# Graph network on one core: column tiles in every group, sources given as 16-bit byte addresses, and a second column tile in two groups of eight

## The chip, the cores and the metric

The kernel runs on one core of one Trainium2 chip. The metric is the device time in microseconds of one execution on that core. Before the change it is 5900.3 us, the median of 3 runs (5895.19 to 5903.73).

## The reference

There are N = 12,500 nodes with 64 features in x and E = 200,000 edges, sorted by their target dst. All is float32.

```python
# outer network, D = 64
h = relu(layernorm(x))
for W, b in ((W1, b1), (W2, b2)):          # two graph convolutions, self loops added
    u = h @ W
    h = relu(segment_sum(u[src] * dinv[src] * dinv[dst], dst) + b)   # dinv = deg ** -0.5
x = x + h
# edge network, H = 128
h = relu(layernorm(x))
e = relu(concat(h[src], h[dst]) @ EW1 + eb1) @ EW2 + eb2
x = x + segment_sum(e, dst) / max(count(dst), 1)
```

## The kernel before, in words

The edges are cut into G = 196 groups of 1,024, and a group into GT = 8 tiles of 128 edges, one edge to a partition. The last group has 3 tiles. Since the edges are sorted, the targets of a group lie in a window of 128 nodes; its first node is the group's base. There are four passes over the groups: "deg" counts the edges of each node, "conv1" and "conv2" are the convolutions, "edge" is the edge network. In a convolution the rows of all nodes, scaled by dinv, stand as a table in HBM (u_tab, 64 floats a row). For each group

- GpSimd (POOL) gathers one row per edge from the table, with one indirect DMA per tile (gather_group, L508, under for_groups), into one of 8 slots of gath. It waits for slot_ready, which VectorE raises when it has copied the indices of the group eight ahead (stage, L725).
- VectorE (DVE) builds a one-hot matrix of the group's targets (make_onehot, L714), one group ahead.
- TensorE (PE) multiplies the gathered rows by the one-hot matrix (sum_group, L1194), eight tiles summed into one PSUM window of 64 x 128.
- VectorE adds this window to acc at the group's base (add_window, L722; the base is loaded into a register by load_base, L359).

acc is a tile of 128 partitions x 12,800 floats that holds features on partitions and nodes along the free dimension. In the convolutions its lower 64 partitions hold the sums and its upper 64 hold u_cols, a copy of the table, transposed (start_from_own, L998 and L999).

**Column tiles.** In every second group (COL_SLOTS = 1, 3, 5, 7 of each round of eight) the last tile is not gathered. Its 128 rows are copied as columns of u_cols instead: a list of its 128 sources is fetched by a DMA of SP (load_columns, L422) into the first partition of hidden. Then for each source a register is loaded and a column of 64 x 1 floats is copied into cols (copy_columns, L334 to L342), the first BY_DVE = 64 of them by VectorE (L340) and the other 64 by ScalarE (L1005, the call is handed to copy_columns as a function). The registers are loaded 32 at a time (L328), and each engine does 32 copies in each group, so that one column tile is ready for every second group; column_steps places these half tiles two or three groups ahead of their use. TensorE turns the 64 x 128 tile around (turn_columns, L1211, placed behind the sum of the group before), ScalarE moves it from PSUM to col_rows (L1013), and sum_group takes col_rows as its eighth tile. TensorE's turn waits for both copyists (cols_by_dve, cols_by_act), the copyists wait for the buffer's earlier turn (cols_turned) and for the list (col_idx_loaded). So 97 of the 1,563 tiles of a pass are column tiles.

**Order of the work.** for_groups runs rounds of eight groups as a hardware loop and unrolls the last ones. Every engine has its own list; there is no planner. Since the nodes come in order, chunks of 512 nodes are finished while the pass still runs: after certain places of a round, ScalarE copies finished sums (stage_chunk, L989), TensorE multiplies them by the next weights (L1177), VectorE scales them (L777, L787) and SP stores the next table (store_table). In conv2 ScalarE also normalises rows (L960) and copies transposed ones (L1032, L1044, L1045). The queue of SP carries the index lists and these stores in one order.

At the front, the sources arrive as integers, ScalarE turns them into floats (L943), TensorE transposes them and ScalarE writes them to src_col (L947). POOL's first work that waits for the stores of the targets is a memset (L528).

Of the kernel before, what the change touches and what calls it, by code (L numbers as in the profile page):

```python
# [6 lines left out]
BF16 = mybir.dt.bfloat16  # L7
I32 = mybir.dt.int32
# [4 lines left out]
P = 128  # L13
EPS = 1e-5
W = 128
# [13 lines left out]
COL_TILE = GT - 1  # L29
COL_SLOTS = (1, 3, 5, 7)  # L30
COL_BUFS = 4
BY_DVE = P // 2
# [4 lines left out]
def gnn_program(nc, x, src, dst, w1, b1, w2, b2, ew1, eb1, ew2, eb2, out):  # L37
# [25 lines left out]
    COLS_EACH = len([g for g in range(G - 1) if g % SLOTS in COL_SLOTS])  # L63
    assert AHEAD < N // CN and CB * H == 512 and MAIN + SLOTS < G
    assert COL_SLOTS == tuple(range(1, SLOTS, 2)) and (G - 1) % 2 == 1 and COL_BUFS == len(COL_SLOTS)
# [6 lines left out]
    base_row = nc.dram_tensor("group_bases", (G,), I32, kind="Internal").ap()  # L72
    extra_row = nc.dram_tensor("group_extra_windows", (G,), F32, kind="Internal").ap()
# [5 lines left out]
    def has_columns(p, g, s):  # L79

        return p in CONVS and s in COL_SLOTS and not (isinstance(g, int) and g >= G - 1)

    def pool_tiles(p, g, s):

        return COL_TILE if has_columns(p, g, s) else tiles(g)

    def pool_count(p, g, s):

        each = 16 * (COL_TILE if p in CONVS and s in COL_SLOTS else GT)
        return uses(g, s, SLOTS) * each + 16 * pool_tiles(p, g, s)  # L90

    def column_use(p, g, s):

        return (CONVS.index(p) * COLS_EACH + uses(g, s, SLOTS) * len(COL_SLOTS) + COL_SLOTS.index(s))

    def index_loads(p, g, s):

        first, j = CONVS.index(p) * COLS_EACH, COL_SLOTS.index(s)
        k = (first + j) % 2
        return len([v for v in range(first + j) if v % 2 == k]) + uses(g, s, SLOTS) * (len(COL_SLOTS) // 2)  # L100

    def column_buffer(p, s, n):

        return (CONVS.index(p) * COLS_EACH + COL_SLOTS.index(s)) % n
# [5 lines left out]
    with ExitStack() as ctx:  # L110
# [6 lines left out]

        x_sb = sb("x_sb", [P, NB, D])
        t_sb = sb("t_sb", [P, NB, D])
        acc = sb("acc", [P, NP])  # L120
# [52 lines left out]
        w1_sb, w2_sb = sb("w1_sb", [D, D]), sb("w2_sb", [D, D])  # L173
        wab_sb, wself_sb = sb("wab_sb", [D, 2, H]), sb("wself_sb", [D, H])
# [7 lines left out]
        ps_iota = ps_a[:, :, W:2 * W]  # L182

# [160 lines left out]
        def column_steps(eng, copy, p, start, n, copied):  # L344

            half = n // 2
            copy_columns(eng, copy, p, COL_SLOTS[0], COL_SLOTS[0], start, half, copied, False)
            copy_columns(eng, copy, p, COL_SLOTS[0], COL_SLOTS[0], start + half, half, copied, True)
# [20 lines left out]
        def _(sp):  # L369
# [35 lines left out]

            for c in range(0, CHUNKS, TABLE_PIECE):
# [8 lines left out]
            def load_columns(p):  # L415
                def body(g, s):
# [7 lines left out]
                return body  # L424

            for_groups(sp, load_columns("conv1"), {SLOTS - 1: lambda c, g: store_table(c, 0)})
# [16 lines left out]
            for_groups(sp, load_columns("conv2"), {3: lambda c, g: store_source(c, 0, a_stored_early)}, BEHIND + 1)  # L443
            late_lists(sp, store_sources)
            store_chunk(b_tab, b_rows, b_copied, b_stored)
            for what, value in stored_chunks(b_stored, range(CHUNKS)) + [(rel_stored, 32)]:
                sp.wait_ge(what, value)
# [32 lines left out]
        def _(pool):  # L480
# [46 lines left out]
            pool.wait_ge(rel_stored, 32)  # L527
# [25 lines left out]
        def _(dve):  # L553
# [71 lines left out]
            dve.wait_ge(src_turned, 1)  # L625
            dve.tensor_scalar(lo_i, rel_i, U - 1, None, ALU.bitwise_and)
# [26 lines left out]
            dve.sem_inc(cols_by_dve, 2)  # L653
# [64 lines left out]
            def add_window(p, g, k, rows):  # L718
                dve.wait_ge(summed[p], g + 1)
                dve.wait_ge(added[p], g + 2)  # L720
                window = acc[0:rows, bass.ds(load_base(dve, g) * U, W)]
                dve.tensor_tensor(window, ps_a[0:rows, k, 0:W], window, ALU.add).then_inc(added[p], 1)  # L722
# [9 lines left out]
            def sweep_sums(p, rows, messages=None):  # L732
# [5 lines left out]
                def body(g, n, j):  # L738
# [10 lines left out]
                    window = acc[0:rows, bass.ds(far_base(dve, g, j) * U, W)]  # L749
                    dve.tensor_tensor(window, ps_a[0:rows, 0, 0:W], window, ALU.add).then_inc(s["added"], 1)  # L750
# [4 lines left out]
            def conv_sums(p, chunk=None):  # L755
# [7 lines left out]
                def body(g, s):  # L763
                    if not (isinstance(g, int) and g + 1 >= G):
                        make_onehot(p, g + 1, (s + 1) % 2)
                    add_window(p, g, s % 2, D)
# [3 lines left out]
                sweep_sums(p, D)  # L770
# [22 lines left out]
            dve.wait_ge(weights_loaded, 16 * 9)  # L793
# [102 lines left out]
            def edge_group(g, s):  # L896
# [3 lines left out]
                add_window("edge", g, s % 2, H)  # L900
# [27 lines left out]
            sweep_sums("edge", H, sweep_messages)  # L928
# [5 lines left out]
        def _(act):  # L934
            for t, d in ((w1_sb[:, :], w1), (w2_sb[:, :], w2), (ew2_sb[:, :], ew2),
                         (wab_sb[:, :, :], ew1.rearrange("(k d) f -> d k f", k=2)),
                         (b1_bc[:, :], b1.partition_broadcast(P)), (b2_bc[:, :], b2.partition_broadcast(P)),
                         (eb2_bc[:, :], eb2.partition_broadcast(P)), (eb1_bc[:, :], eb1.partition_broadcast(P)),
                         (eb1_col[:, :], eb1.rearrange("(p a) -> p a", a=1))):
# [3 lines left out]
            act.activation(src_f[0:R, :], src_i[0:R, :], ACT.Copy).then_inc(src_ready, 1)  # L943
            act.wait_ge(src_turned, 1)
# [22 lines left out]
            act.sem_inc(cols_by_act, 2)  # L967
# [391 lines left out]
```

## Time and profile before

| | |
|---|---|
| median of 3 runs | 5900.3 us |
| profiled execution | 5900.17 us |
| its span, first to last instruction | 5898.0 us |
| GpSimd (POOL) busy | 4322.1 us, 73% |
| VectorE (DVE) busy | 3081.0 us, 52% |
| TensorE (PE) busy | 2881.7 us, 49% |
| ScalarE (ACT) busy | 1876.9 us, 32% |

The profile is of one execution. "Busy" counts an engine's own instructions; register operations, register loads, waits and the issuing of DMAs by SP are the sequencer's and not counted. A group row gives busy time, the mean duration of one instruction, and the idle time of the engine before it with what ended it; "issue" means that nothing in the profile was waited for. A duration runs to the acknowledgement of the last write, so that neighbours on an engine overlap, and the distance from start to start is shorter than the duration.

### The profile page before, as it was taken

To read this page: it belongs to the slowest core of one execution; us is meant where nothing else is said; L and a number is where in the kernel's file an instruction comes from. 1 tells how busy PE (TensorE), PEld (TensorE's weight loads), DVE (VectorE), ACT (ScalarE), POOL (GpSimd) and SP (SyncE) were. 2 spreads that over 40 slices of the span, in tenths; PEclk is the share of its full clock that TensorE was granted. 3 is DMA by queue.
4 is the path that set the end of the run, shared out by engine and by line. 5 is a ranking of instruction groups with operands and counts; after the bars stand their busy time and mean duration, and the time that the engine had idled before them with its cause. 6 is when DMAs were issued, how large, how long until landed. Compare 5 with 4: busy or idle time off the path is not lost.

```text
span 5898.0 us, 107243 instructions
## 1 busy us (share of the span) xinstructions
PE 2881.7 (49%) x15680; PEld 2618.7 (44%) x15681; DVE 3081.0 (52%) x15584; ACT 1876.9 (32%) x13351; POOL 4322.1 (73%) x4612
## 2 busy tenths in 40 slices
PE   4444444444444444444444444486555555555555
PEld 4333333333333343333333334365555555555555
DVE  5566666666666376666666666634333333333333
ACT  3544333344433444444444444411111111111111
POOL 2677777777777677777777777757777777777776
PEclk9656666555555555555555555568877888777777
DMA  2211111111111111111111111133332333333332
GB/s 43 46 29 30 30 29 29 30 30 30 30 29 29 28 28 31 31 31 31 31 31 31 31 31 31 31 98 94 85 86 85 86 85 86 85 85 86 85 86 78
DMA packets 281164, 297.88 MB, mean 51 GB/s; under 512 B 131968, under 2 KB 183112, under 8 KB 280220
## 3 DMA queue, kind: packets, MB, share of 16 engines
q0 software_dynamic: 143840, 198.80, 13.8%
q1 hardware_dynamic: 135504, 93.23, 5.7%
q14 instruction: 626, 5.13, 0.3%
q8 instruction: 26, 0.43, 0.0%
q10 hardware_dynamic: 1168, 0.30, 0.0%
HBM read 267.94 MB, written 24.07 MB: 50 GB/s over the span
## 4 chain that ended last, share of the span: by engine, by line
POOL 72%; issue 24%; DVE 1%; DVEq 1%; PE 1%; POOLq 1%; DMA 0%; SPq 0%; ACT 0%; ACTq 0%
POOL gath L508 72%; DVEq L359 1%; POOLq L514 0%; PE ps_z L1167 0%; DVE onehot L587 0%; DMA conv_table<-t_sb 0%; PE ps_a L1194 0%; DVE onehot_t L647 0%; POOLq L515 0%; PE ps_z L1150 0%; DVE t_sb L707 0%; DVE hi_hot L635 0%; POOLq L275 0%; PE ps_e L1253 0%; DMA gath<-in_dst 0%
## 5 line engine op out<-in xcount | busy, mean ns | idle before, releaser
L508 POOL DMA_INDIRECT gath<-conv_table,idx x2932 | 2772.3, 946 | 942.9 <-issue 892.7
L1194 PE MATMUL ps_a<-onehot,gath 128*64 128x128 f32 x5864 | 1336.6, 421 | 1969.5 <-DMA gath<-conv_table,idx 1916.0
L1194 PEld LDWEIGHTS ps_a<-onehot,gath 128*64 128x64 f32 x5864 | 1193.6, 226 | 2070.9 <-issue 1884.2
L340 DVE COPY hidden<-acc 64x1 f32 x12416 | 1578.5, 150 | 924.5 <-issue 924.5
L508 POOL DMA_INDIRECT gath<-source_table,idx x1563 | 1519.2, 972 | 509.9 <-issue 475.8
L1005 ACT ACTIVATE hidden<-acc 64x1 f32 x12416 | 1376.2, 198 | 798.1 <-issue 798.1
L1303 PE MATMUL ps_e<-b_win,onehot_t 128*128 128x128 f32 x3126 | 664.0, 399 | 829.0 <-DVE onehot_t L865 829.0
L1303 PEld LDWEIGHTS ps_e<-b_win,onehot_t 128*128 128x128 f32 x3126 | 619.1, 304 | 866.1 <-issue 470.4
L877 DVE TENSOR_TENSOR hidden<-ps_e,gath 128x1024 f32<-128x1024 f32 x196 | 239.3, 1221 | 1264.3 <-DMA gath<-source_table,idx 1248.4
L714 DVE TENSOR_TENSOR onehot<-ps_a,rel_col 128x1024 f32<-128x1024 f32 x588 | 715.4, 1217 | 137.2 <-issue 131.6
L1093 ACT ACTIVATE hidden<-hidden 128x1024 f32<-128x1024 f32 x196 | 206.6, 1054 | 1696.6 <-DVE hidden L877 1696.6
L1194 PE MATMUL ps_a<-onehot,hidden 128*128 128x128 f32 x3126 | 443.9, 303 | 1.9 <-ACT hidden L1093 1.9
L1194 PEld LDWEIGHTS ps_a<-onehot,hidden 128*128 128x128 f32 x3126 | 435.8, 223 | 2.7 <-ACT hidden L1093 2.7
L1013 ACT ACTIVATE b_win<-ps_e 128x64 f32<-128x64 f32 x194 | 42.8, 221 | 1090.9 <-PE ps_e L1211 1090.9
L722 DVE TENSOR_TENSOR acc<-ps_a,acc 64x128 f32 (+1 forms) x588 | 164.5, 280 | 290.9 <-PE ps_a L1194 245.5
L865 DVE TENSOR_SCALAR onehot_t<-rel_bc,pidx 128x1024 f32<-128x1024 bf16 x196 | 149.0, 760 | 17.8 <-issue 9.0
L1194 PE MATMUL ps_a<-onehot,b_win 128*64 128x128 f32 x388 | 119.1, 409 | 0.0
L725 DVE COPY idx<-src_col 128x8 int32 (+1 forms) x588 | 103.7, 179 | 12.8 <-DMA conv_table<-t_sb 12.8
L1211 PE MATMUL ps_e<-ident,hidden 64*128 64x64 f32 x194 | 67.2, 347 | 45.0 <-DVE hidden L340 44.9
L1194 PEld LDWEIGHTS ps_a<-onehot,b_win 128*64 128x64 f32 x388 | 84.7, 227 | 0.0
L1211 PEld LDWEIGHTS ps_e<-ident,hidden 64*128 64x128 f32 x194 | 33.5, 173 | 107.3 <-issue 107.3
L538 POOL TENSOR_TENSOR gath<-deg_stage,gath 8x16 f32 x98 | 20.6, 210 | 76.5 <-ACT deg_stage L976 48.6
(130 smaller groups left out, 1177.1 us busy)
## 6 DMA issues: line engine op xcount, KB each, us to landing
rel_bc<-relative_targets_bf SPq DMA_DIRECT2D x196, 256.0 KB
gath<-conv_table,idx POOLq DMA_INDIRECT x2932, 2.4
gath<-source_table,idx POOLq DMA_INDIRECT x1563, 2.5
b_win<-target_table SPq DMA_DIRECT2D x196, 64.0 KB
source_table<-onehot_t SPq DMA_DIRECT2D x25, 256.0 KB, 2.4
target_table<-hidden SPq DMA_DIRECT2D x25, 256.0 KB, 2.4
conv_table<-t_sb SPq DMA_DIRECT2D x5, 640.0 KB, 7.9
conv_table<-t_sb SPq DMA_DIRECT2D x25, 128.0 KB
```

The costliest lines, as they stand in the source:

```text
L340: last = copy(cols[:, b, first + j:first + j + 1], u_cols[:, bass.ds(node, 1)])
L508: pool.indirect_dma_start(out=gath[:, s, c, 0:width], out_offset=None, in_=table, in_offset=bass.IndirectOffsetOnAxis(ap=idx[:, s, c:c + 1 ...
L714: dve.tensor_tensor(onehot[:, k, 0:n, :], ps_iota[:, k, :].unsqueeze(1).to_broadcast([P, n, W]), rel_col[:, bass.ds(g * GT, n)].unsqueeze( ...
L722: dve.tensor_tensor(window, ps_a[0:rows, k, 0:W], window, ALU.add).then_inc(added[p], 1)
L725: dve.tensor_copy(idx[:, s, :], src_col[:, bass.ds(g * GT, GT)]).then_inc(slot_ready[p], 1)
L865: dve.tensor_scalar(onehot_t[:, k, :], rel_bc[:, k, :], pidx[:, 0:1], None, ALU.is_equal).then_inc(onehot_t_ready, 1)
L877: dve.tensor_tensor(hidden[:, k, 0:n, :], ps_e[:, k, 0:n * H].rearrange("p (c f) -> p c f", f=H), gath[:, s, 0:n, :], ALU.add).then_inc(me ...
L1005: columns = column_steps(act, lambda out, col: act.activation(out, col, ACT.Copy), p, BY_DVE, P - BY_DVE, cols_by_act)
L1093: act.activation(rows, rows, ACT.Relu).then_inc(hidden_ready, 1)
L1194: last = pe.matmul(ps_a[0:lhs.shape[1], k, 0:W], lhs, onehot[:, k, c, :], start=(c == 0), stop=(c == n - 1))
L1211: pe.transpose(ps_e[:, column_buffer(p, s, 2), 0:D], cols[:, column_buffer(p, s, COL_BUFS), :], ident[D:2 * D, D:2 * D]).then_inc(cols_tur ...
L1303: last = pe.matmul(ps_e[:, k, c * H:(c + 1) * H], onehot_t[:, k, c * P:(c + 1) * P], b_win[:, k, :], start=True, stop=True)
```

## The change

- Every group but the last one has a column tile, its eighth. The groups at places 2 and 6 of each round of eight have two, their seventh and eighth (COL_FIRST names the first column tile of each place).
- The lists of sources hold 16-bit byte addresses into u_cols. ScalarE computes them once at the front, 4 x source + U_BASE, and SP stores them in HBM (addr_row); SP then fetches the lists of four groups with one DMA.
- A copy moves four bytes (uint8) from the address in the register. copy_columns does a whole tile, or two, at one place, three groups ahead. VectorE copies 48 columns of a tile, ScalarE 80; registers are loaded 32 at a time (48 = 32 + 16, 80 = 32 + 32 + 16).
- u_cols lies in the lower 64 partitions of acc and the sums in the upper 64. For this, the weights are kept in both halves (three more weight loads in ScalarE's queue), and the products that read acc use the upper half.
- acc is placed first in SBUF, and the scratch memory for GpSimd's DMA descriptors is set to 8192 bytes.

```diff
-COL_TILE = GT - 1
-COL_SLOTS = (1, 3, 5, 7)
+COL_FIRST = (7, 7, 6, 7, 7, 7, 6, 7)
+COL_MOST = 2
 COL_BUFS = 4
-BY_DVE = P // 2
+COL_AHEAD = 3
+HALF = SLOTS // 2
+BY_DVE = 48
+VALUES = 32
...
-        u_cols = acc[D:2 * D, :]
-        cols = hidden[D:2 * D, 0, 0:COL_BUFS, :]
-        col_idx = hidden[0:1, 1, 0:2, :].bitcast(I32)
-        col_rows = b_win[:, :, 0:D]
+        u_cols, sums, h_cols = acc[0:D, :], acc[D:2 * D, :], acc[D:2 * D, :]
+        u_bytes = u_cols.bitcast(U8)
+        U_BASE = nc.lookup_mloc(acc).addr
+        assert U_BASE + 4 * NP <= 1 << 16
+        cols = hidden[0:D, 0, :, :].rearrange("p (b t) e -> p b t e", t=COL_MOST)
+        col_idx = hidden[0:1, 1, :, :].rearrange("a c f -> a (c f)").bitcast(U16).rearrange(
+            "a (h s t e) -> a h s t e", h=2, s=HALF, t=COL_MOST)
+        col_rows = b_win[:, :, :].rearrange("p k (t d) -> p k t d", d=D)
...
-        def load_values(eng, row):
+        def load_addresses(eng, row):
+
             _, values = nc.values_load_multi_w_load_instructions(
-                row, engines=[eng.engine], min_val=0, max_val=N - 1,
+                row, engines=[eng.engine], min_val=U_BASE, max_val=U_BASE + 4 * (N - 1),
                 skip_runtime_bounds_check_because="sources are nodes, at most N - 1")
-            return values
-
-        def copy_columns(eng, copy, p, g, s, first, n, copied, whole):
-
-            u, k, b = column_use(p, g, s), column_buffer(p, s, 2), column_buffer(p, s, COL_BUFS)
-            eng.wait_ge(col_idx_loaded[k], index_loads(p, g, s) * 16 + 16)
-            eng.wait_ge(cols_turned, u + 1)
+            return [nc.s_assert_within(v - U_BASE, 0, 4 * (N - 1), skip_runtime_bounds_check_because=
+                                       "sources are nodes, at most N - 1") for v in values]
+
+        def copy_columns(eng, copy, p, g, s, first, end, copied):
+
+            half = index_half(p, s)
+            eng.wait_ge(col_idx_loaded[half % 2], (half // 2 + uses(g, s, SLOTS)) * 16 + 16)
+            eng.wait_ge(cols_turned, column_use(p, g) + 1)
             eng.sem_inc(any_turn, 1)
-            for j, node in enumerate(load_values(eng, col_idx[0:1, k, first:first + n])):
-                last = copy(cols[:, b, first + j:first + j + 1], u_cols[:, bass.ds(node, 1)])
-            if whole:
-                last.then_inc(copied, 1)
+            for t in range(COL_FIRST[s] - (GT - COL_MOST), COL_MOST):
+                out = cols[:, column_buffer(p, s, COL_BUFS), t, :].bitcast(U8)
+                for e in range(first, end, VALUES):
+                    row = col_idx[0:1, half % 2, s % HALF, t, e:min(e + VALUES, end)]
+                    for j, node in enumerate(load_addresses(eng, row)):
+                        last = copy(out[:, 4 * (e + j):4 * (e + j) + 4], u_bytes[:, bass.ds(node, 4)])
+            last.then_inc(copied, 1)
...
             def step(g, s):
-                part = s % 2
-                ahead = 3 - part
-                g, s = g + ahead, (s + ahead) % SLOTS
-                if not isinstance(g, int) or g < G - 1:
-                    copy_columns(eng, copy, p, g, s, start + part * half, half, copied, part == 1)
+                if has_columns(p, g + COL_AHEAD):
+                    copy_columns(eng, copy, p, g + COL_AHEAD, (s + COL_AHEAD) % SLOTS, first, end, copied)
             return step
...
+            sp.wait_ge(src_ready, 2)
+            sp.dma_start(addr_row.rearrange("(r k) e -> r (k e)", k=2), addr_rows[0:R, :]).then_inc(rel_stored, 16)
...
                 def body(g, s):
-                    if not has_columns(p, g, s):
+                    if s % HALF:
                         return
-                    u, k = column_use(p, g, s), column_buffer(p, s, 2)
-                    sp.wait_ge(cols_by_dve, u + 1)
-                    sp.wait_ge(cols_by_act, u + 1)
-                    sp.dma_start(col_idx[0:1, k, :], src[bass.ds(g * GE + COL_TILE * P, P)].rearrange(
-                        "(a n) -> a n", a=1)).then_inc(col_idx_loaded[k], 16)
+                    half = index_half(p, s) % 2
+                    sp.wait_ge(cols_by_dve, g + consumed + 1)
+                    sp.wait_ge(cols_by_act, g + consumed + 1)
+                    sp.dma_start(col_idx[0:1, half], addr_row[bass.ds(g, HALF), (GT - COL_MOST) * P:].rearrange(
+                        "s (t e) -> s t e", t=COL_MOST).unsqueeze(0)).then_inc(col_idx_loaded[half], 16)
...
-            pool.wait_ge(rel_stored, 32)
+            pool.wait_ge(rel_stored, 48)
...
+            dve.wait_ge(src_ready, 2)
...
+            act.activation(addr_rows[0:R, :], src_i[0:R, :], ACT.Copy, scale=4.0, bias=float(U_BASE)
+                           ).then_inc(src_ready, 1)
...
-                    if has_columns(p, g + 1, (s + 1) % SLOTS):
-                        turn_columns(p, g + 1, (s + 1) % SLOTS)
+                    turn_columns(p, g + 1, (s + 1) % SLOTS)
+                turn_columns(p, 0, 0)
...
-    nc = bacc.Bacc("TRN2", target_bir_lowering=False, num_devices=1)
+    nc = bacc.Bacc("TRN2", target_bir_lowering=False, num_devices=1, dynamic_dma_scratch_size=8192)
```

## Rows read from the trace of the kernel before

**Rows 1.** The page: engines' busy times, the chain, and two groups of instructions.

```profile
PE 2881.7 (49%) x15680; PEld 2618.7 (44%) x15681; DVE 3081.0 (52%) x15584; ACT 1876.9 (32%) x13351; POOL 4322.1 (73%) x4612
...
POOL 72%; issue 24%; DVE 1%; DVEq 1%; PE 1%; POOLq 1%; DMA 0%; SPq 0%; ACT 0%; ACTq 0%
...
L508 POOL DMA_INDIRECT gath<-conv_table,idx x2932 | 2772.3, 946 | 942.9 <-issue 892.7
L1194 PE MATMUL ps_a<-onehot,gath 128*64 128x128 f32 x5864 | 1336.6, 421 | 1969.5 <-DMA gath<-conv_table,idx 1916.0
```

**Rows 2.** Windows of the three passes: length, then busy us (count) of each engine.

```profile
169.00:2000.00 1831.00, 771.31 (x3424) 687.49 (x3425) 1123.11 (x6896) 737.37 (x6349) 1384.56 (x1465) 0.60 0.13 29
2019.00:3851.00 1832.00, 822.72 (x3732) 718.34 (x3731) 1160.90 (x7160) 819.54 (x6549) 1385.48 (x1465) 0.59 0.13 31
3886.00:5882.00 1996.00, 1162.69 (x6639) 1106.52 (x6639) 683.70 (x1080) 237.04 (x242) 1519.24 (x1563) 0.78 0.32 88
```

**Rows 3.** Timeline of 11 us in conv1: start, length, engine, line, count, idle before.

```profile
1008.76 1.22 DVE L714 TENSOR_TENSOR onehot<-ps_a,rel_col 128x1024 f32<-128x1024 f32 x1 [2.86 <-issue]
...
1011.01 3.51 ACT L1005 ACTIVATE hidden<-acc 64x1 f32 x32 [2.08 <-issue]
...
1012.25 4.07 DVE L340 COPY hidden<-acc 64x1 f32 x32 [1.99 <-issue]
...
1018.15 0.28 DVE L722 TENSOR_TENSOR acc<-ps_a,acc 64x128 f32 x1 [0.60 <-issue]
```

**Rows 4.** Register loads by line: count, ns min/median/max; L328 loads 32, L359 one.

```profile
L328 ACTq TENSOR_LOAD <-hidden x388: 1937/1964/2258, 182.6 to 3822.2; - x194
L328 DVEq TENSOR_LOAD <-hidden x388: 2095/2100/2135, 182.7 to 3825.3; - x194
...
L359 DVEq TENSOR_LOAD <-base_sb x686: 298/315/636, 44.5 to 5886.3; - x172
```

**Rows 5.** The register operation ahead of each column copy, same columns.

```profile
L1005 ACTq FUSED_REGOPS  x12416: 46/46/52, 184.8 to 3827.8; - x198
...
L340 DVEq FUSED_REGOPS  x12416: 57/57/65, 184.9 to 3831.4; - x198
```

**Rows 6.** Eight L960 in a row between the passes: timeline, then ns min/median/max.

```profile
3871.67 2.76 ACT L960 ACTIVATE t_sb<-x_sb,shift,rstd 128x64 f32<-128x64 f32 x8 [0.65 <-DVE shift L602]
...
L960 ACT ACTIVATE t_sb<-x_sb,shift,rstd x7: 424/424/439, 3871.7 to 3873.7; 128x64 f32<-128x64 f32 x7
```

**Rows 7.** Groups of ScalarE, 169 to 3851 us: busy us, mean ns, idle before.

```profile
L1005 ACT ACTIVATE hidden<-acc 64x1 f32 x12416 | 1376.2, 198 | 798.1 <-issue 798.1
L1013 ACT ACTIVATE b_win<-ps_e 128x64 f32<-128x64 f32 x194 | 42.8, 221 | 1090.9 <-PE ps_e L1211 1090.9
...
L998 ACT ACTIVATE acc<-ps_e 64x512 f32 (+1 forms) x36 | 21.3, 591 | 33.5 <-PE ps_e L1158 31.8
```

**Rows 8.** Timeline of VectorE at the start of conv2.

```profile
2018.31 0.68 DVE L725 COPY idx<-src_col 128x8 int32<-128x8 int32 x8 [2.12 <-DMA conv_table<-t_sb]
```

**Rows 9.** Timeline of ScalarE in conv2, chunk work ahead of a burst.

```profile
2222.63 1.43 ACT L960 ACTIVATE chunk_sums<-x_sb,shift,rstd 128x64 f32 x4 [2.11 <-DVE shift L602]
2223.97 0.20 ACT L1013 ACTIVATE b_win<-ps_e 128x64 f32<-128x64 f32 x1
```

**Rows 10.** ScalarE's register load behind them, ns and start.

```profile
L328 ACTq TENSOR_LOAD <-hidden x1: 1954/1954/1954, 2223.6 to 2223.6; - x1
```

**Rows 11.** Timeline of the front.

```profile
26.30 1.91 ACT L943 ACTIVATE gath<-gath 98x2048 f32<-98x2048 int32 x1 [18.86 <-DMA gath<-in_src]
...
31.17 1.49 ACT L947 ACTIVATE src_col<-ps_a 128x392 int32<-128x392 f32 x2 [2.96 <-PE ps_z L1116]
...
37.99 2.10 POOL L528 MEMSET gath<- 8x1600 f32 x1 [29.42 <-DMA relative_targets_bf<-rel_rows_b]
...
42.85 0.26 POOL L538 TENSOR_TENSOR gath<-deg_stage,gath 8x16 f32 x1 [2.76 <-ACT deg_stage L976]
```

**Rows 12.** DMA issues: KB each, median us from issue to landing.

```profile
gath<-conv_table,idx POOLq DMA_INDIRECT x2932, 2.4
```

More of the change, by code:

```diff
@@ L77, in tiles, with has_columns, column_use, index_half @@
         return LAST_TILES if isinstance(g, int) and g == G - 1 else GT
-    def has_columns(p, g, s):
-        return p in CONVS and s in COL_SLOTS and not (isinstance(g, int) and g >= G - 1)
+    def has_columns(p, g):
+        return p in CONVS and not (isinstance(g, int) and g >= G - 1)
     def pool_tiles(p, g, s):
-        return COL_TILE if has_columns(p, g, s) else tiles(g)
+        return COL_FIRST[s] if has_columns(p, g) else tiles(g)
     def pool_count(p, g, s):
-        each = 16 * (COL_TILE if p in CONVS and s in COL_SLOTS else GT)
+        each = 16 * (COL_FIRST[s] if p in CONVS else GT)
         return uses(g, s, SLOTS) * each + 16 * pool_tiles(p, g, s)
[L92 to L100, printed above, removed]
+    def column_use(p, g):
+        return CONVS.index(p) * (G - 1) + g
     def column_buffer(p, s, n):
-        return (CONVS.index(p) * COLS_EACH + COL_SLOTS.index(s)) % n
+        return (CONVS.index(p) * (G - 1) + s) % n
+    def index_half(p, s):
+        return CONVS.index(p) * HALVES + s // HALF
     def uses(g, s, ring):
@@ L356, in column_steps @@
+        def column_steps(eng, copy, p, first, end, copied):
+            for g in range(COL_AHEAD):
+                copy_columns(eng, copy, p, g, g, first, end, copied)
+            def step(g, s):
+                if has_columns(p, g + COL_AHEAD):
+                    copy_columns(eng, copy, p, g + COL_AHEAD, (s + COL_AHEAD) % SLOTS, first, end, copied)
             return step
@@ L442, in store_sources @@
                     store_source(c, c % 2, a_stored[when][c % 2])
-            for_groups(sp, load_columns("conv2"), {3: lambda c, g: store_source(c, 0, a_stored_early)}, BEHIND + 1)
+            for_groups(sp, load_columns("conv2"), {HALF - 1: lambda c, g: store_source(c, 0, a_stored_early)}, BEHIND + 1)
             late_lists(sp, store_sources)
             store_chunk(b_tab, b_rows, b_copied, b_stored)
-            for what, value in stored_chunks(b_stored, range(CHUNKS)) + [(rel_stored, 32)]:
+            for what, value in stored_chunks(b_stored, range(CHUNKS)) + [(rel_stored, 48)]:
                 sp.wait_ge(what, value)
@@ L716, in make_onehot, with add_window @@
                                   ALU.is_equal).then_inc(onehot_ready[p], 1)
-            def add_window(p, g, k, rows):
+            def add_window(p, g, k):
                 dve.wait_ge(summed[p], g + 1)
                 dve.wait_ge(added[p], g + 2)
-                window = acc[0:rows, bass.ds(load_base(dve, g) * U, W)]
-                dve.tensor_tensor(window, ps_a[0:rows, k, 0:W], window, ALU.add).then_inc(added[p], 1)
+                into, ps = (sums, ps_sums) if p in CONVS else (acc, ps_a)
+                window = into[:, bass.ds(load_base(dve, g) * U, W)]
+                dve.tensor_tensor(window, ps[:, k, 0:W], window, ALU.add).then_inc(added[p], 1)
             def stage(p, g, s):
@@ L748, in body @@
                     dve.wait_ge(s["summed"], n + 1)
-                    window = acc[0:rows, bass.ds(far_base(dve, g, j) * U, W)]
-                    dve.tensor_tensor(window, ps_a[0:rows, 0, 0:W], window, ALU.add).then_inc(s["added"], 1)
+                    into, ps = (sums, ps_sums) if p in CONVS else (acc, ps_a)
+                    window = into[:, bass.ds(far_base(dve, g, j) * U, W)]
+                    dve.tensor_tensor(window, ps[:, 0, 0:W], window, ALU.add).then_inc(s["added"], 1)
                     dve.wait_ge(s["added"], n + 2)
@@ L899, in edge_group @@
                     make_onehot_t(g + 2, (s + 2) % SLOTS)
-                add_window("edge", g, s % 2, H)
+                add_window("edge", g, s % 2)
                 if two_ahead:
@@ L988, in stage_chunk @@
                 act.wait_ge(added[p], g + 2)
-                act.activation(chunk_sums[0:rows, :], acc[0:rows, bass.ds(c * CN, CN)], ACT.Copy
+                act.activation(chunk_sums[0:rows, :], (sums if p in CONVS else acc)[:, bass.ds(c * CN, CN)], ACT.Copy
                                ).then_inc(chunk_staged[p], 1)
@@ L1249, in turn_early, with table_products @@
                 last.then_inc(rows_turned["edge"], 1)
-            def table_products(ps, chunk, side, done):
+            low, high = slice(0, D), slice(D, 2 * D)
+            def table_products(ps, chunk, half, side, done):
                 for j in range(CB):
-                    last = pe.matmul(ps[:, j * H:(j + 1) * H], chunk[:, j * P:(j + 1) * P], wab_sb[:, side, :],
-                                     start=True, stop=True)
+                    last = pe.matmul(ps[:, j * H:(j + 1) * H], chunk[:, j * P:(j + 1) * P],
+                                     wab_sb[half, side, :], start=True, stop=True)
                 last.then_inc(done, 1)
```

118 lines of the change are left out of this document (68 added, 50 removed).

## The prediction, made before the changed kernel ran

> **What bounds the kernel now.** I read the page first: POOL is busy 73% of the span, and the chain that ended last is 72% POOL at L508 and 24% "issue" [rows 1]. The windows give three passes: 169 to 2000 us (conv1), 2019 to 3851 (conv2) and 3886 to 5882 (edge), with 1,465 gathers counted in each conv window [rows 2]; by the loop bounds it is 1,466 (the windows cut one), since 195 groups of eight tiles and one of three make 1,563 tiles and 97 of them are copied as columns. 1831 us over 1,466 is 1.249 us a gather: 0.946 busy and about 0.30 of "issue" in front of each [rows 1]. So a conv pass is gathers end to end, and a group of 7.5 gathers lasts 9.37 us.
>
> Next, what ScalarE and VectorE do meanwhile. Each copies 64 columns of every second group in two bursts of 32. ScalarE's burst takes 3.51 us for 32, or 0.107 us a copy, behind an idle of 2.08; VectorE's 4.07 us, 0.126 a copy, behind 1.99 [rows 3]. The idle is the register load: 32 values take 1.96 us on ScalarE and 2.10 on VectorE, one value 0.315 on VectorE [rows 4]. Each copy also has a fused register operation of 46 ns (ScalarE) or 57 ns (VectorE) before it [rows 5]. A burst in every group (32 copies on each) costs ScalarE 5.5 us, and VectorE 6.1 beside some 2.1 us of its other work (1.22, 0.28 and a 0.60 wait, [rows 3]). Both fit into 9.37, VectorE with one microsecond to spare.
>
> **POOL's part.** The change takes 98 more gathers in each pass for the first column tile (195 instead of 97) and 49 for the second (25 groups at place 2, 24 at place 6): 147 of 1,466. 147 x 1.249 = 184 us a pass, 367 in all, if POOL stays the bound; its group is then about 6.75 x 1.249 = 8.43 us.
>
> **ScalarE's part.** It now gets 80 of 128 columns of 1.25 tiles: 100 copies a group instead of 32. Three terms.
>
> Copies. Today's register operation scales the node number by 4 and adds the table's address. The new table of 16-bit values holds byte addresses, from which the code subtracts the base that the tile's own address adds again, so nothing is left to compute; I take it that the operation goes. No row can show that, so the opposite is a rival. What is a copy then? Eight queued activations at L960 take 2.76 us and each 424 ns, so (2.76 - 0.42) / 7 = 0.334 us from start to start, an overlap of 90 ns; the first, not queued, takes 439 [rows 6]. The column copy lasts 198 ns [rows 7]: less 15 for being queued and less 90 overlap is 93 ns; three more elements at (591 - 221) / 448 = 0.83 ns (L998 with 512 elements, L1013 with 64) make 95. So 0.095 is the engine's own, and 0.107 (nothing gained) the upper end. The lower end is VectorE's 0.075 ((0.68 - 0.16) / 7 for static 8-element copies, [rows 8]), if ScalarE is as quick; its own rows speak against it, so I take 0.095: 9.5 us a group, already over 9.37.
>
> Loads. A tile needs 32 + 32 + 16 values. At today's price per value, (1.96 - 0.315) / 31 = 0.053, these are 1.96, 1.96 and 1.11 us; if two-byte values cost half per value, 1.14, 1.14 and 0.71. No row has a two-byte load; I take the middle: 1.55, 1.55, 0.91. What is hidden? Without the register operation the sequencer can run ahead: four L960 in a row end at 2224.06, so the last starts at 2223.64, and L1013 behind it at 2223.97 [rows 9], but the load that follows both starts at 2223.6 [rows 10]: one instruction runs and two wait when it begins. Three copies, 0.28 us, are therefore the least that covers a load; at most all of it is covered. The middle between leaves 0.635, 0.635 and 0.315, 1.585 a tile, 1.98 a group (ends: 0 and 5.2).
>
> Rest: one turned-rows activation, 0.22, and the chunk work. ScalarE is busy 737 + 820 us in the two windows [rows 2]; less the copies' 1376, the turned rows' 43 and the start's 2 x 21 (L998 and its twin L999, [rows 7]) that is 96 us over 390 groups, 0.25. Together 0.47.
>
> Sum: 9.5 + 1.98 + 0.47 = 11.95 us a group, over POOL's 8.43.
>
> The Trainium skill (ScalarE: Activation LUTs, section What ACT_TABLE_LOAD costs) speaks against the change too, and for 0.095 rather than 0.107: an activation with immediate scale and bias lasts 186 ns plus 0.833 per element, and neighbours overlap by 93 ns; by it a copy is an estimated 96 ns and the copies 9.6 us a group. The trace's 198 and 90 agree within 15 ns.
>
> The skill (Advanced Engine Details and Errata, section Engine Queue Depths) states a queue of 8 on ScalarE. By it a load has an estimated 0.75 us of cover; the whole would be about 7480 us with loads at today's price and 6500 at half. The trace here shows two waiting behind one that runs, which does not contradict it.
>
> **VectorE's part.** 60 copies a group at 0.075 to 0.126 us, loads of 32 and 16 values (2.10 and 0.32 + 15 x 0.058 = 1.18): with 0.075, 4.5 + 1.25 x 3.28 + 2.1 = 10.7 with no load covered, less with cover. ScalarE ends later as long as both are treated alike, so VectorE adds nothing. The wait moves too: TensorE's turn of group g+1 stands behind sum g and waits for both copyists; behind it wait sum g+1, VectorE's add_window and ScalarE's turned rows. Copies run three groups ahead, which evens out groups of one and two tiles but not a rate.
>
> **Costed at nothing, with cover.** SP's index loads: one for four groups instead of one for each odd one, issued four groups early; SP's table stores stand behind its waits, and only the last ones are awaited by the next pass, after copies that end together. TensorE: 1.25 instead of 0.5 transposes a group, each at most one L1194 matmul (0.42), in a wait of 1916 us over the passes [rows 1]. Front: the address activation (like 1.91 us at L943) falls into ScalarE's wait of 2.96 for the source transposes; VectorE's new wait for it, over at 30.1, stands behind its wait for the same transposes, over at 31.1; the address store puts off POOL's memset at 37.99, whose successor waits 2.76 us anyway; three more weight loads go ahead of L943, which waits 18.86 us for the sources [rows 11]. Without these covers: 5 us together. Halves of acc swapped: same instructions. The descriptor scratch cut to 8192: a gather is awaited about 2.4 us after its issue at 1.25 a piece, two in flight [rows 12]; if that were too many, the edge pass would be longer too, by up to 1.15 x 1,563 = 1800 us; I give it nothing.
>
> **Sum.** 195 x 11.95 = 2330 us a conv pass in place of 1831: +499, twice +998. The profiled execution took 5900.2 (span 5898.0), the median is 5900.3, so no correction: **6900 us** (5900 + 998). The ends of the terms: all loads hidden, 9.97 a group, 195 x 9.97 = 1944, +226, 6126; copies at 0.107 and 0.28 of cover at today's price, 16.4 a group, +2720, 8620.
>
> **Rivals.**
> 1. *POOL stays the bound* (other side). ScalarE's copy must cost under (8.43 - 0.47) / 100 = 0.080 us with every load hidden; the sign turns at (9.37 - 0.47) / 100 = 0.089. For it: VectorE's static copies at 0.075, and that today's 0.107 is met even by the first pair of a burst, when no queue stands, so it may be the sequencer's. Against: the overlap of 90 ns in ScalarE's queue. Time: 5900 - 367 = 5533. Chance 0.15.
> 2. *The register operation stays* or nothing overlaps: 10.7 + 1.25 x 5.02 + 0.47 = 17.4 us a group, 3400 a pass, 9040. With what lies between it and the upper part of the forecast, that is all over 7600 us: chance 0.17.
> 3. *Loads nearly vanish*: 6126, the low part of my forecast.
> 4. *A balance by accident*, within 0.2% (about what a measurement of this kernel tells from no change): 0.03.
>
> **How the numbers follow.** The forecast, ScalarE bound with loads partly bare, 6000 to 7600, has 0.65; it holds both choices of the load's price around its middle. Rival 1 has 0.15, the balance 0.03, what lies above 7600 us 0.17. The range runs from rival 1's 5530 to 7600 and leaves out 0.17. The likeliest case's own range is 6000 to 7600. Faster 0.15, same 0.03, slower 0.65 + 0.17 = 0.82.
>
> **What would show it.** The edge pass stays 1996 us and gathers stay 0.946 busy. Conv passes last about 2330 each; POOL's L508 gathers of conv_table show idle released by VectorE's idx (slot_ready) and not by issue. ScalarE's L1005 successor has 2 x 244 x 80 = 39,040 activations, 0.095 apart, with no fused operation between and gaps of 0.4 to 1.3 us before bursts. Wrong would be: conv passes of 1650 us; copies 0.08 apart or less; VectorE's gaps longer than ScalarE's; two-byte loads at 1.96 us or well under 1.13; a fused operation still ahead of each copy.

## The result, and the profile after

The changed kernel takes 13,064.6 us (median of 4 runs, 13,059.4 to 13,069.2) against 5902.0 us of the kernel before in the same runs: a ratio of 2.2139, with an interval of 2.2101 to 2.2178. That is slower, as forecast, but by 7162 us where the forecast had 998, and far above the range's end of 7600.

The page of the changed kernel comes first: busy times, the chain that ended last, and the costliest groups.

```profile
PE 2976.9 (23%) x15974; PEld 2695.8 (21%) x15975; DVE 3336.4 (26%) x26592; ACT 4387.8 (34%) x40172; POOL 4040.9 (31%) x4318
...
issue 54%; ACT 30%; POOL 11%; ACTq 4%; DVE 1%; PE 0%; DVEq 0%; POOLq 0%; DMA 0%; SPq 0%
...
L1033 ACT ACTIVATE hidden<-acc 64x4 uint8 x39040 | 3878.3, 189 | 6684.5 <-issue 6682.0
L528 POOL DMA_INDIRECT gath<-conv_table,idx x2638 | 2493.1, 945 | 8214.6 <-DVE idx L747 7525.8
L356 DVE COPY hidden<-acc 64x4 uint8 x23424 | 1790.6, 173 | 4729.5 <-issue 4728.4
L1227 PE MATMUL ps_a<-onehot,gath 128*64 128x128 f32 x5276 | 1210.7, 421 | 7370.7 <-ACT b_win L1040 6346.6
...
L744 DVE TENSOR_TENSOR acc<-ps_a,acc 64x128 f32 (+1 forms) x588 | 170.4, 290 | 3440.9 <-PE ps_a L1227 3433.3
```

Against [rows 1], POOL has gone from 72% of the chain to 11%, and "issue" from 24% to 54%: most of the time is now idle time in which the chain's engines wait for nothing that the profile counts. The register loads are not counted; they stand in rows of their own (ACTq, DVEq), as work of the engine's sequencer. The groups show who waits for whom, from the back of the ring to its front. POOL's gathers of conv_table cost what they did (945 ns) and wait 7526 us for VectorE's idx. VectorE's sum waits for TensorE, TensorE waits 6347 us for ScalarE's turned rows (b_win), and ScalarE, ahead of its column copies, sits idle for 6682 us on "issue". No engine is busy for more than 34% of the span.

The windows of the three passes, with the columns of [rows 2] and the short stretch behind each conv pass counted in with it:

```profile
168.00:5562.00 5394.00, 805.67 (x3630) 709.65 (x3630) 1254.93 (x12426) 1994.71 (x19767) 1246.69 (x1319) 0.54 0.04 9
5562.00:11049.00 5487.00, 900.60 (x3978) 785.12 (x3977) 1301.81 (x12714) 2082.96 (x19977) 1246.63 (x1320) 0.53 0.04 10
11049.00:13042.00 1993.00, 1181.52 (x6630) 1125.86 (x6629) 682.39 (x1077) 236.13 (x242) 1516.87 (x1563) 0.75 0.32 88
```

The edge pass takes 1993 us, as before (1996). From the first gather to the edge pass it is 10,881 us, where it was 3886 - 169 = 3717: +7164, so the whole difference lies in the two conv passes. One lasts about 27.7 us a group (5394 / 195) instead of 9.4. POOL has lost its 147 gathers a pass (1319 and 1320 are counted) and its saving is invisible.

What the idle time is, the register loads say. By line: count, ns min/median/max, first and last start; then two single loads of ScalarE.

```profile
L339 ACTq TENSOR_LOAD <-hidden x1464: 3359/6671/7227, 183.0 to 11004.6; - x183
L339 DVEq TENSOR_LOAD <-hidden x976: 3582/5351/7427, 183.1 to 10973.9; - x196
...
L339 ACTq TENSOR_LOAD <-hidden x1: 6670/6670/6670, 2015.5 to 2015.5; - x1
...
L339 ACTq TENSOR_LOAD <-hidden x1: 3372/3372/3372, 2024.3 to 2024.3; - x1
```

And ScalarE's timeline around them: one column tile, 32 + 32 + 16 copies.

```profile
2013.50 3.15 ACT L1033 ACTIVATE hidden<-acc 64x4 uint8 x32 [5.63 <-issue]
2022.25 3.15 ACT L1033 ACTIVATE hidden<-acc 64x4 uint8 x32 [5.60 <-issue]
2027.71 1.63 ACT L1033 ACTIVATE hidden<-acc 64x4 uint8 x16 [2.30 <-issue]
```

A load of 32 two-byte values takes 6.67 us on ScalarE, where one of 32 four-byte values took 1.96 [rows 4]; 16 take 3.37. The copies, 0.19 us long, are as forecast: (3.15 - 0.19) / 31 = 0.095 us from start to start. The load that starts at 2015.5 meets a burst that runs until 2016.65, so 1.1 us of it are covered and ScalarE stands for 5.60. The burst's last copy starts at 2016.46, ten spacings of 0.095 after the load: ten copies wait behind the one that runs. The starts in the trace show the same ten at 1072 of ScalarE's 1464 loads, and fewer at the others. The tile takes 5.63 + 3.15 + 5.60 + 3.15 + 2.30 + 1.63 = 21.46 us; times 1.25 tiles that is 26.8 of the group's 27.7.

VectorE in the same stretch has the same shape, with dearer loads and cheaper copies, (2.62 - 0.15) / 31 = 0.080 here, and only 48 values a tile:

```profile
2006.73 2.62 DVE L356 COPY hidden<-acc 64x4 uint8 x32 [6.61 <-issue]
2011.93 1.22 DVE L356 COPY hidden<-acc 64x4 uint8 x16 [2.59 <-issue]
```

### The profile page after: what moved, and what is told of

Read it like the earlier page. It is cut to its first block, busy times and chain, and to the rows that moved or that the text cites. A ratio compares the mean times of both kernels' runs of the same rounds, so it can differ in the third digit from the quotient of the medians.

```text
span 13057.6 us, 122270 instructions
## 1 busy us (share of the span) xinstructions
PE 2976.9 (23%) x15974; PEld 2695.8 (21%) x15975; DVE 3336.4 (26%) x26592; ACT 4387.8 (34%) x40172; POOL 4040.9 (31%) x4318
## 4 chain that ended last, share of the span: by engine, by line
issue 54%; ACT 30%; POOL 11%; ACTq 4%; DVE 1%; PE 0%; DVEq 0%; POOLq 0%; DMA 0%; SPq 0%
ACT hidden L1033 28%; POOL gath L528 11%; ACTq L339 3%; ACT b_win L1040 0%; DVEq L370 0%; ACT acc L1027 0%; ACT chunk_sums L1017 0%; PE ps_a L1227 0%; ACT chunk_sums L988 0%; ACT chunk_sums L1078 0%; ACT acc L1077 0%; DVE onehot L607 0%; PE ps_z L1200 0%; ACT onehot_t L1065 0%; DVE onehot_t L668 0%
## 5 line engine op out<-in xcount | busy, mean ns | idle before, releaser
L1033 ACT ACTIVATE hidden<-acc 64x4 uint8 x39040 | 3878.3, 189 | 6684.5 <-issue 6682.0
L528 POOL DMA_INDIRECT gath<-conv_table,idx x2638 | 2493.1, 945 | 8214.6 <-DVE idx L747 7525.8
L356 DVE COPY hidden<-acc 64x4 uint8 x23424 | 1790.6, 173 | 4729.5 <-issue 4728.4
L1227 PE MATMUL ps_a<-onehot,gath 128*64 128x128 f32 x5276 | 1210.7, 421 | 7370.7 <-ACT b_win L1040 6346.6
L1227 PEld LDWEIGHTS ps_a<-onehot,gath 128*64 128x64 f32 x5276 | 1064.6, 225 | 7436.1 <-issue 3914.6
L1227 PE MATMUL ps_a<-onehot,b_win 128*64 128x128 f32 x976 | 267.8, 394 | 0.0
L1227 PEld LDWEIGHTS ps_a<-onehot,b_win 128*64 128x64 f32 x976 | 204.9, 220 | 0.0
L1210 PE MATMUL ps_z<-w_sb,chunk_sums 64*128 64x64 f32 x352 | 74.4, 378 | 424.2 <-ACT chunk_sums L1017 424.2
L1210 PEld LDWEIGHTS ps_z<-w_sb,chunk_sums 64*128 64x128 f32 x352 | 70.0, 291 | 427.8 <-issue 409.1
L1247 PE MATMUL ps_e<-ident,hidden 64*128 64x64 f32 x488 | 139.3, 323 | 48.4 <-ACT hidden L1033 48.4
```

Of the source, the lines that this page charges most:

```text
L356: last = copy(out[:, 4 * (e + j):4 * (e + j) + 4], u_bytes[:, bass.ds(node, 4)])
L528: pool.indirect_dma_start(out=gath[:, s, c, 0:width], out_offset=None, in_=table, in_offset=bass.IndirectOffsetOnAxis(ap=idx[:, s, c:c + 1 ...
L1033: columns = column_steps(act, lambda out, col: act.activation(out, col, ACT.Copy), p, BY_DVE, P, cols_by_act)
L1210: last = pe.matmul(ps_z[:, 0, j * D:(j + 1) * D], chunk_sums[0:rows, j * P:(j + 1) * P], weights, start=True, stop=True)
L1227: last = pe.matmul((ps_sums if p in CONVS else ps_a)[:, k, 0:W], lhs, onehot[:, k, c, :], start=(c == 0), stop=(c == n - 1))
```

## The experiments

Four explanations stood at the start. **A**: a register load of two-byte values is dear by itself. **B**: the load is slow because the engine's queue is full and busy when it runs. **C**: the instructions themselves arrive late, so that there are gaps which no load fills. **D**: the second column tile, in groups 2 and 6 of a round, does not fit the ring of buffers and upsets it. Unless said otherwise a diff is against the changed kernel.

### Lists of four-byte values

The lists are stored and loaded in 32 bits; being twice as long, two groups come at a time instead of four. Copies, tiles and register loads stay the same in number and order; the fetches of lists double.

```
-HALF = SLOTS // 2
+HALF = 2
...
-    addr_row = nc.dram_tensor("column_addresses", (G, GE), U16, kind="Internal").ap()
+    addr_row = nc.dram_tensor("column_addresses", (G, GE), I32, kind="Internal").ap()
...
-        col_idx = hidden[0:1, 1, :, :].rearrange("a c f -> a (c f)").bitcast(U16).rearrange(
+        col_idx = hidden[0:1, 1, :, :].rearrange("a c f -> a (c f)").bitcast(I32).rearrange(
...
-        addr_rows = acc[:, 0:RE // 2].bitcast(U16)
+        addr_rows = acc[:, 0:RE].bitcast(I32)
...
```

> The changed kernel with the address lists in 32 bits instead of 16 and fetched for two groups at a time instead of four; all else as changed. Theory A (a register load costs about four times as much for each two-byte value as for each four-byte one): the loads go back to 1.96 us for 32 values and 1.11 for 16 on ScalarE, copies stay 0.095 apart, about ten queued copies (0.95 us) cover part of each load; a group costs ScalarE 9.5 + 1.25 x (1.0 + 1.0 + 0.2) + 0.8 = 13.0 us, the whole 7000 to 7350 us. Theory B (the loads are slow because they now run beside a full queue of copies, or because of where the lists lie): loads stay near 6.7 us, the whole near 13000. Theory C (the instructions themselves arrive late): near 13000 too, with gaps that no load fills.

Measured: 7315.4 us, 1.2408 of the kernel before (1.2388 to 1.2429). Of the 7162 us, 5749 are gone with the type of the list, and with them C, under which they would have stayed. Of this kernel, loads by line, the group of copies, and one burst of the timeline:

```profile
L339 ACTq TENSOR_LOAD <-hidden x1464: 1018/1942/2286, 183.8 to 5259.0; - x183
...
L1033 ACT ACTIVATE hidden<-acc 64x4 uint8 x39040 | 3856.3, 189 | 952.4 <-issue 950.2
...
1011.27 3.15 ACT L1033 ACTIVATE hidden<-acc 64x4 uint8 x32 [0.99 <-issue]
```

The same 39,040 copies at the same pace, and 1464 loads that leave 0.65 us idle each (950 / 1464). The load of 1.94 us shows 0.99 of itself: 0.95 is covered, ten copies' time.

### One column tile in every group

```
-COL_FIRST = (7, 7, 6, 7, 7, 7, 6, 7)
+COL_FIRST = (7, 7, 7, 7, 7, 7, 7, 7)
```

> The changed kernel with one column tile in every group and no second one; lists stay 16-bit. Theory A and B: ScalarE's load time falls by the second tile's share: a group costs 7.6 + (6.67 + 6.67 + 3.37 - 2.85) + 0.8 = 22.3 us, a pass 4350, the whole about 10900 us. If the second tile were what breaks a balance (theory D: uneven groups, too short a lead), it would be near 5900 - 2 x 98 x 1.249 = 5655.

Measured: 10,973.3 us (2 runs), 1.8608 (1.8571 to 1.8645). The group of copies of this kernel:

```profile
L1033 ACT ACTIVATE hidden<-acc 64x4 uint8 x31200 | 3097.5, 189 | 5367.6 <-issue 5367.2
```

A fifth fewer copies, a fifth less idle (5367 against 6682): the time goes by the number of tiles. D, by which this kernel would have come near 5655, falls.

### The load measured by itself

At the front of ScalarE's part of the kernel before, 14 register loads with nothing queued; each is followed by one copy that uses its last value. The lists hold zeros. The core of the diff against the kernel before:

```
...
+            probe_load(act, probe[0:1, 0:32])
+            probe_load(act, probe[0:1, 0:16])
+            probe_load(act, probe[0:1, 0:8])
+            probe_load(act, probe[0:1, 0:2])
+            probe_load(act, probe[0:1, 0:1])
+            probe_load(act, halves16[0:1, 0:32])
+            probe_load(act, halves16[0:1, 0:16])
...
+            probe_load(act, bytes8[0:1, 0:16])
+            probe_load(act, probe[0:1, 0:32:2])
+            probe_load(act, halves16[0:1, 0:32:2])
+            probe_load(act, halves16[0:1, 1:17])
...
```

> The kernel before with fourteen register loads on ScalarE at the very front, the engine's queue empty, each followed by one copy that uses the last value: 32, 16, 8, 2, 1 values of four bytes; 32, 16, 8, 2, 1 of two bytes; 16 of one byte; 16 of four bytes and 16 of two bytes with every second one skipped; 16 of two bytes from an odd place. Theory A: 1.96, 1.11, 0.7, 0.37, 0.32 us for four bytes, 6.7, 3.4, 1.7, 0.5, 0.3 for two; one byte like two. Theory B: two bytes cost what four bytes cost. The strided ones tell whether the cheap load needs neighbours. The whole is within 30 us of the kernel before.

Measured: 5910.4 us for the whole (one run; the loads add to the front). The single loads, ns and start. In order of start they are four-byte values 32, 16, 8 and 1; two-byte 32, 16, 8 and 1; one-byte 16; every second four-byte value, 16; every second two-byte value, 16; 16 two-byte values from an odd place. Each was run once. The two loads of two values are not shown (0.50 us for four-byte values and 0.46 for two-byte ones). The first two take longer than in the kernels, where 32 four-byte values take 1.94 and 16 take 1.02.

```profile
L942 ACTq TENSOR_LOAD <-hidden x1: 2180/2180/2180, 1.0 to 1.0; - x1
L942 ACTq TENSOR_LOAD <-hidden x1: 1176/1176/1176, 3.3 to 3.3; - x1
L942 ACTq TENSOR_LOAD <-hidden x1: 543/543/543, 4.6 to 4.6; - x1
L942 ACTq TENSOR_LOAD <-hidden x1: 284/284/284, 5.9 to 5.9; - x1
L942 ACTq TENSOR_LOAD <-hidden x1: 6732/6732/6732, 6.4 to 6.4; - x1
L942 ACTq TENSOR_LOAD <-hidden x1: 3372/3372/3372, 13.2 to 13.2; - x1
L942 ACTq TENSOR_LOAD <-hidden x1: 1717/1717/1717, 16.7 to 16.7; - x1
L942 ACTq TENSOR_LOAD <-hidden x1: 263/263/263, 19.2 to 19.2; - x1
L942 ACTq TENSOR_LOAD <-hidden x1: 3391/3391/3391, 19.6 to 19.6; - x1
L942 ACTq TENSOR_LOAD <-hidden x1: 3387/3387/3387, 23.1 to 23.1; - x1
L942 ACTq TENSOR_LOAD <-hidden x1: 5402/5402/5402, 26.6 to 26.6; - x1
L942 ACTq TENSOR_LOAD <-hidden x1: 4464/4464/4464, 32.2 to 32.2; - x1
```

With an empty queue the two-byte load is as slow as in the kernel (6.73 and 6.67), so B falls and A stands. One value costs the same in either type (0.28 and 0.26). Each further two-byte value costs (6.732 - 3.372) / 16 = 0.210 us, each further four-byte one 0.06. Size alone is not what decides, for 16 four-byte values that are not neighbours take 3.39 us, as 16 two-byte or one-byte neighbours do. Of the forms measured, a row of neighbouring four-byte values is the cheap one; every other pays about 0.21 us a value or more from eight values on. Why is not shown.

### Four-byte lists, 16 values at a time

If ten copies wait behind the one that runs, a load of 16 values (1.02 us) should nearly vanish, and ScalarE's 2.5 more loads a group cost next to nothing.

```
-VALUES = 32
+VALUES = 16
```

on top of the four-byte lists.

> As the kernel with 32-bit lists, with registers loaded 16 at a time instead of 32. Theory A with a queue that holds about ten copies: a load of 16 (1.11 us) is nearly covered by what is queued (0.95), so a copy costs about 0.10 us with its share of a load: 100 x 0.10 + 0.8 = 10.8 us a group on ScalarE, the whole near 6450 us. Without cover by the queue it would be 9.5 + 1.25 x 5 x 1.11 + 0.8 = 17.2 us a group, 8950 us, worse than with loads of 32.

Measured: 6528.6 us, 1.1074 (1.1056 to 1.1093). Loads and copies of this kernel, and the window of its two conv passes with the columns of [rows 2]:

```profile
L339 ACTq TENSOR_LOAD <-hidden x2440: 1002/1020/1522, 184.0 to 4472.8; - x188
...
L1033 ACT ACTIVATE hidden<-acc 64x4 uint8 x39040 | 3894.0, 190 | 135.3 <-issue 111.1
...
168.00:4480.00 4312.00, 1676.61 (x7506) 1471.05 (x7504) 2637.93 (x25095) 4081.50 (x39725) 2491.29 (x2638) 0.59 0.12 24
```

2440 loads in place of 1464, and 111 us of idle in place of 950. The kernel before, measured beside this one, took 5897.2 us. The 631 us above it are ScalarE's: it is busy for 4081.5 of the 4312 us, and a group takes (6528.6 - 5897.2) / 2 / 195 + 9.37 = 10.99 us, of which its 100 copies are 9.5. The forecast's sum without loads was 9.97.

### One tile and 16 values, then an even split

Two runs: first COL_FIRST all 7 on top of the last kernel, then also

```
-BY_DVE = 48
+BY_DVE = 56
```

so that ScalarE has 72 columns instead of 80, and VectorE 56.

> 32-bit lists, loads of 16, one column tile in every group and no second one; ScalarE still copies 80 of 128 columns. Theory A: ScalarE needs 80 x 0.10 + 0.8 = 8.8 us a group and POOL 7 x 1.249 = 8.74: both at the edge, the whole 5655 to 5750 us, faster than the kernel before. If a tile in every group cost more for another reason (the turn and its waits), it stays above 5900.

> As the one-tile kernel with 32-bit lists and loads of 16, with VectorE copying 56 columns and ScalarE 72. Theory A: ScalarE 72 x 0.10 + 0.8 = 8.0, VectorE 56 x 0.10 + 2.2 = 7.8, POOL 8.74 us a group: POOL is the bound again, conv passes of 8.74 x 195 = 1705 + 10, the whole 5655 to 5680 us. No faster than the one with 80 if that is already POOL's.

Measured: 5766.7 us, 0.9774 (0.976 to 0.9789), and 5655.1 us, **0.9584** (0.957 to 0.9597). The second beats both kernels. In the first TensorE still waited for ScalarE's rows; in the second it waits for the gathers again. The first fence is of the first, the second of the second, with its conv1 window:

```profile
L1227 PE MATMUL ps_a<-onehot,gath 128*64 128x128 f32 x5472 | 1237.8, 417 | 1460.5 <-ACT b_win L1040 1177.7
```

```profile
L528 POOL DMA_INDIRECT gath<-conv_table,idx x2736 | 2583.9, 944 | 883.9 <-issue 827.1
L1227 PE MATMUL ps_a<-onehot,gath 128*64 128x128 f32 x5472 | 1222.9, 413 | 1444.4 <-DMA gath<-conv_table,idx 824.1
...
171.00:1878.00 1707.00, 789.99 (x3521) 697.35 (x3522) 1235.02 (x11608) 1461.69 (x14279) 1290.40 (x1368) 0.61 0.16 30
```

POOL waits for "issue" alone again, and the conv1 pass takes 1707 us, 1368 gathers at 1.248. POOL's part was priced right: 98 fewer gathers in each of two passes, 2 x 98 x 1.249 = 245 us, and the medians differ by 5899.9 - 5655.1 = 244.8.

### A second tile once a round

On top of the four-byte lists with 16 values: one second tile in eight groups, and 60 columns for VectorE.

```
-COL_FIRST = (7, 7, 6, 7, 7, 7, 6, 7)
+COL_FIRST = (7, 7, 7, 7, 6, 7, 7, 7)
-BY_DVE = 48
+BY_DVE = 60
```

> 32-bit lists, loads of 16, one column tile in every group and a second in one of eight groups, VectorE 60 columns, ScalarE 68. POOL 6.875 x 1.249 = 8.59 us a group; ScalarE 1.125 x 68 x 0.10 + 0.8 = 8.5, VectorE 1.125 x 60 x 0.10 + 2.2 = 9.0. Theory A: VectorE bounds, the whole about 5750 us; at best POOL's 5620.

Measured: 5831.8 us, 0.9881 (0.9865 to 0.9896), 82 above what I expected and 177 above the one-tile version. The chain that ended last, and TensorE, in this kernel:

```profile
DVE 38%; POOL 24%; issue 22%; DVEq 10%; PE 2%; ACT 2%; DMA 1%; ACTq 0%; POOLq 0%; SPq 0%
...
L1227 PE MATMUL ps_a<-onehot,gath 128*64 128x128 f32 x5376 | 1201.2, 413 | 1641.1 <-DVE onehot L735 1054.4
```

It waits for VectorE's one-hots, made between VectorE's copies: with 60 columns VectorE ends last. Whether the 60 columns or the second tile itself costs the time is not shown, as no other split was tried with it.

### The register operation brought back

The four-byte lists with 16 values, but holding node numbers, so that each copy needs its address computed.

```
...
-            return [nc.s_assert_within(v - U_BASE, 0, 4 * (N - 1), skip_runtime_bounds_check_because=
+            return [nc.s_assert_within(v * 4, 0, 4 * (N - 1), skip_runtime_bounds_check_because=
...
-            act.activation(addr_rows[0:R, :], src_i[0:R, :], ACT.Copy, scale=4.0, bias=float(U_BASE)
+            act.activation(addr_rows[0:R, :], src_i[0:R, :], ACT.Copy, scale=1.0, bias=0.0
...
```

> As the two-tile kernel with 32-bit lists and loads of 16 (6529 us), but the list holds node numbers, so that each copy has its register operation (times 4, plus the base) again. If the sequencer is what paced the copies before, copies are 0.107 apart on ScalarE and 0.126 on VectorE, no queue builds up and every load is bare: 5 x (1.02 + 16 x 0.107) x 1.25 + 0.8 = 17.9 us a group, 195 x 17.9 x 2 + 2240 = 9200 us. If the queue builds up all the same, it stays near 6529.

Measured: 9096.3 us (2 runs), 1.5417 (1.5388 to 1.5445), against 6528.6 without the operation. The operation and the copies of this kernel, and one burst of the timeline:

```profile
L1033 ACTq FUSED_REGOPS  x39040: 37/37/43, 184.0 to 7050.3; - x200
...
L1033 ACT ACTIVATE hidden<-acc 64x4 uint8 x39040 | 4127.5, 192 | 2407.9 <-issue 2404.0
...
1005.53 1.67 ACT L1033 ACTIVATE hidden<-acc 64x4 uint8 x16 [0.93 <-issue]
```

On ScalarE the copies of a burst hardly move apart, (1.67 - 0.19) / 15 = 0.099 us instead of 0.095, yet 2404 us of idle are back: 0.985 for each of 2440 loads of 1.02 us. With the operation no queue builds up: by the starts in the trace no copy waits when 2131 of the 2440 loads begin, and at most three at the others, where without it ten wait at 1783. So the loads stand bare. So leaving the operation out pays through the lead it gives the sequencer, more than through the copy. The idle gives back (2404 - 111) = 2293 of the 2568 us.

### The best version with 32 values at a time

```
-VALUES = 16
+VALUES = 32
```

on top of the 5655 us version.

> As the kernel of 5655 us (32-bit lists, one tile in every group, 56 and 72 columns) with registers loaded 32 at a time. Theory A with a queue of about ten copies: ScalarE's 72 values load in 1.94 + 1.94 + 0.54 us, of which about 1.0 + 1.0 stay bare: 6.8 + 2.0 + 0.8 = 9.6 us a group, the whole about 6000 us, slower than the kernel before although nothing but the size of a load differs. If loads of 16 were of no use, it stays at 5655.

Measured: 6063.7 us, 1.0277 (1.026 to 1.0294). The copies of this kernel:

```profile
L1033 ACT ACTIVATE hidden<-acc 64x4 uint8 x28080 | 2759.2, 189 | 798.8 <-issue 797.9
```

The size of a load decides here between 4% faster and 3% slower than the kernel before.

## Why the prediction was right about the side and wrong about the size

- **POOL's part** held: 147 fewer gathers a pass at an unchanged 0.945 us, and where POOL is the bound again its saving is 245 us for 196 gathers, as priced. The rival in which POOL stays the bound fell for the changed kernel.
- **The copies** held: 39,040 of them on ScalarE, 0.095 us apart, with no register operation ahead. Rival 1 took today's 0.107 for the sequencer's pace, and the runs agree: in the kernel before no copy waits at 367 of its 388 loads on ScalarE, and without the operation the copies are 0.095 apart. But that is the engine's own pace, above the 0.080 which the rival needed. The Trainium skill (ScalarE: Activation LUTs, section What ACT_TABLE_LOAD costs) has 186 ns plus 0.833 an element with 93 ns of overlap, an estimated 96 ns; the trace's 189 ns and 95 apart agree.
- **The cover** came out about right for 32 values, by luck. I took the middle between three copies' time and the whole load, 0.915 us, and that upper end was itself the mispriced load; for 16 values the same rule gave 0.595. Measured was 0.95 to 1.1 for either size, with ten copies waiting behind the running one at most loads: the cover is the queue's, not a share of the load. The Trainium skill (Advanced Engine Details and Errata, section Engine Queue Depths) states 8 for ScalarE; by that the cover would be an estimated 8 x 0.095 = 0.76 us. The trace shows ten waiting and differs.
- **The price of a two-byte load is the step that failed.** The prediction had "if two-byte values cost half per value" as one end, today's four-byte price as the other, and took the middle, 1.55 us for 32 values. It is 6.67: 4.3 times the chosen value and 3.4 times the upper end. Both ends came from the belief that a narrower value cannot cost more; no row of the trace had a two-byte load, so nothing excluded it. Among the things that would show it wrong, two-byte loads at 1.96 us or under 1.13 stood; a dearer one was not even named there. The side does not hang on this step: with four-byte lists and loads nearly covered the same 39,040 copies still cost 631 us more than the kernel before.
- **The sum with the measured term**: loads of a tile 6.67 + 6.67 + 3.37 = 16.71 us, less 3 x 0.95 of cover, is 13.86; times 1.25 is 17.3 a group; with 9.5 and 0.47 it is 27.3, or 5323 us a pass. That makes 5900 + 2 x (5323 - 1831) = 12,884, 1.4% under the measured 13,065. With four-byte lists the same sum has 1.94 + 1.94 + 1.02 - 2.85 = 2.05 a tile, 12.53 a group, 7126 us; measured 7315. The sum runs low in both, and with loads nearly covered the group has 10.99 where it gives 9.97. The starts of ScalarE's instructions in the trace of the 6528.6 us kernel split this last microsecond. Where a load falls between two copies (2054 times), they start 0.165 us apart and not 0.095: 0.4 us a group, in gaps too short for the idle column. The turned rows and the chunk work, with the gaps and loads around them, take 1.0 where the sum had 0.47. About 0.1 is left to copies slightly over 0.095 apart.
- **ScalarE ends last**, as assumed: TensorE waits 6347 us for its rows. Yet VectorE's gaps before 32 copies are the longer ones (6.61 against 5.60), which the prediction had named as a sign of being wrong. It is not one, since VectorE loads 48 values a tile and ScalarE 80, and in total VectorE idles 4728 us before its copies and ScalarE 6682. Of what was costed at nothing, the front and the scratch show no cost: the front ends with the first gather at 168 us, and the edge pass is unchanged with the smaller scratch.
- **The range** had the wrong shape: its upper end was priced from known rows where an operation without a row decided, and the 0.17 above 7600 was given to a register operation that stays, which did not happen. What landed there came by another cause.

## What to carry to other kernels

When a change swaps the type, stride or alignment of what an instruction reads, the old row is a row of another instruction: leave its price open upwards, for "half the bytes" is no upper bound. Count each instruction of a sequencer against the lead that it has, as ten queued copies (0.95 us) hide a load of 1.02 us almost wholly and one of 6.67 hardly, and one register operation for each copy uses up the lead. A helper engine that takes work from the bound must be dosed: one tile a group split 56 and 72 with loads of 16 gives 0.958, while the tile more in every fourth group, split 48 and 80, spares the bound 98 gathers, makes the helper the bound and gives 1.107.

## What the runs showed of the hardware, unexpected

- Register loads on ScalarE with nothing queued, 16 values: 1.18 us (1.02 in the kernels) for neighbouring four-byte values, 3.37 for two-byte ones, 3.39 for one-byte ones, 3.39 for every second four-byte value, 4.46 for two-byte ones from an odd place, 5.40 for every second two-byte one. With one value there is no difference (0.28 and 0.26).
- Ten activations waited behind the running one when the sequencer began its next load, at 1072 of 1464 loads.
- A register operation of 37 ns ahead of each copy changed the spacing by 4 ns on ScalarE and the time of the whole by 2568 us.
- The descriptor scratch of 8192 shows no effect: gathers of source_table take 0.971 us busy (0.972 before) and the edge pass 1993 us (1996 before).
